# Splitting attention scores into two float32r parts that lie in the two halves of TensorE's array

## The diff under test

Projections of q and k are cut into two float32r parts instead of three bfloat16 ones, and three pairs of parts make 48 rows in place of 112. Heads of even number lie in partitions 0 to 63 of the stacks, heads of odd number in 64 to 127, so that a stack holds two heads in one column block. In a slot, `st` and `mx` now work on heads of opposite parity. The weights' columns are put in another order first (`columns_by_dim`), so that the parts are stored and refilled with fewer, larger transfers. The maxima become one float32r row, transposed straight from `mrow` and placed by ScalarE's queue. Image scores are computed key-major for all heads at once (`ipk`, three pairs of parts) and transposed back (`ipt`). There are three work banks in place of two, one bank for `pv` in place of two, and a new plan of pieces by step. Numerators and denominators are placed from `og` directly, without a round through DRAM. In the prologue most of the first batch's values are computed ahead of the first `mx`.

```diff
     ND = len(TILES)
-    PAIRS = [(0, 0), (1, 0), (2, 0), (0, 1), (1, 1), (0, 2), (1, 2)]
+    PARTS = 2
+    PAIRS = [(0, 0), (0, 1), (1, 0)]
     SR = DH * len(PAIRS)
...
+    MIDDLE = [
+        [("q", 0, 2)],
+        [("q", 0, 1), ("k", 0, 1)],
+        [("mt", 1, 1), ("k", 0, 2)],
+        [("k", 0, 1), ("q", 1, 1)],
+        [("q", 1, 2)],
+        [("k", 1, 2)],
+        [("mt", 2, 1), ("k", 1, 2)],
+        [("pt", 0, 1), ("qk", 2, 2)],
+        [("pt", 1, 1), ("qk", 2, 2)],
...
+    NW = 3
...
+        def columns_by_dim(weights, ordered, t, odd):
+
+            rows = TILES[t][1]
+            n = rows // DH // 2
+            at = slice(128 * t, 128 * t + rows)
+            nch = ordered.shape[1]
+            return (ordered[:, :, at].rearrange("p c (d two h) -> p two c d h", d=DH, h=n)[:, odd],
+                    weights[:, 0:nch, at].rearrange("p c (h two d) -> p two c d h", two=2, d=DH)[:, odd])
...
+        def halves_of(kind, t):
+
+            scratch, rows = scratch_of(kind, t)
+            stack, width = (qst, S) if kind == 0 else (kst, T)
+            pairs_of_heads = slice(t * HT // 2, (t * HT + rows // DH) // 2)
+            for odd in range(2):
+
+                source = scratch[0:PARTS * rows].rearrange("(r two h) s -> two r h s", two=2, h=rows // DH // 2)[odd]
+                for slot, n in ((RUN[kind], PARTS), (AGAIN[kind], 1)):
+                    at = odd * HALF + slot * DH
+                    yield stack[at:at + n * DH, pairs_of_heads, :], source[0:n * DH, :, 0:width]
...
-                    pe.wait_ge(m_parts, NG * b + i + 1)
-                    last = nc.tensor.matmul(bank[0:3 * GH * NT, 0:128], mparts[:, :], idb[:, :], start=True, stop=True)
-                elif kind in ("ips", "ips_first"):
-                    if kind == "ips_first":
-                        pe.wait_ge(kip_in, 16 * len(PAIRS))
-                    for n in range(NT):
-                        for j in range(GH):
-                            h = i * GH + j
-                            last = nc.tensor.matmul(bank[:, (n * GH + j) * NIP:(n * GH + j + 1) * NIP],
-                                                    qst[0:SR, h, n * QT:(n + 1) * QT],
-                                                    kipst[:, h, bass.ds(NIP * b, NIP)],
-                                                    start=True, stop=True)
+                    n = NG * b + i
+                    pe.wait_ge(mx_read, SLOTS * NT * (n + 1))
+                    last = nc.tensor.transpose(bank[0:GH * NT, 0:128], mrow[:, n % 2, :], idf[:, :])
+                elif kind in ("ipk", "ipk_first"):
+                    if kind == "ipk_first" and i == 0:
+                        pe.wait_ge(kip_made, PARTS * ND)
+                    wait_drained(made_in(b), [("q", 0), ("q", 1)] if i == 0 else [("qk", 2)])
+                    tiles = (0, 1) if i == 0 else (2,)
+                    for m, (pq, pk) in enumerate(PAIRS):
+                        for t in tiles:
+                            rows = TILES[t][1]
+                            cols = 128 if rows == 128 else rows // DH * NIP
+                            last = nc.tensor.matmul(bank[0:cols, :], kipb[0:rows, t, pk, b, 0:cols].bitcast(f32r),
+                                                    parts[0:rows, 2 * t, pq, :].bitcast(f32r),
+                                                    start=(m == 0 and t == tiles[0]),
+                                                    stop=(m == len(PAIRS) - 1 and t == tiles[-1]))
+                elif kind in ("ipt", "ipt_first"):
+                    wait_drained(phase, [(kind.replace("ipt", "ipk"), j) for j in range(2)])
+                    for n in (2 * i, 2 * i + 1):
+                        at = n % 2 * H * NIP
+                        nc.tensor.transpose(bank[:, at:at + 128], ipk[:, 0, n * QT:(n + 1) * QT], idf[:, :])
+                        last = nc.tensor.transpose(bank[:, at + 128:at + H * NIP], ipk[0:H * NIP - 128, 1, n * QT:(n + 1) * QT],
+                                                   idf[0:H * NIP - 128, 0:H * NIP - 128])
...
                 bank = wide_bank[j] if wide else st_bank[j % 2]
-                nc.tensor.matmul(bank[0:KT, :], kst[:, h, kt * KT:(kt + 1) * KT], qst[:, h, :],
+                at = j % 2 * HALF
+                nc.tensor.matmul(bank[0:KT, :], kst[at:at + SR + 1, h // 2, kt * KT:(kt + 1) * KT].bitcast(f32r),
+                                 qst[at:at + SR + 1, h // 2, :].bitcast(f32r),
                                  start=True, stop=True).then_inc(st_done, 1)
...
             def mx(b, u, j):
 
                 g, n = u // NT, u % NT
-                h = g * GH + j
+                h = g * GH + (j ^ 1)
                 i = UNITS * b + u * SLOTS + j
                 if n == 0 and j == 0 and g % 2 == 0:
-                    pe.wait_ge(stacked[g // 2], 16 * 2 * len(PAIRS) * (b + 1))
-                if not (isinstance(i, int) and i < 2):
+                    pe.wait_ge(stacked[g // 2], 16 * FILLS * (b + 1))
+                if i >= 2:
                     pe.wait_ge(mx_read, i - 1)
-                nc.tensor.matmul(mx_bank[j % 2][:, 0:T], qst[0:SR, h, n * QT:(n + 1) * QT], kst[0:SR, h, :],
+                at = h % 2 * HALF
+                nc.tensor.matmul(mx_bank[j % 2][:, 0:T], qst[at:at + SR, h // 2, n * QT:(n + 1) * QT].bitcast(f32r),
+                                 kst[at:at + SR, h // 2, :].bitcast(f32r),
                                  start=True, stop=True).then_inc(mx_done, 1)
 
             def pv(b, s):
...
                 g, kt = s // NT, s % NT
                 if kt == 0:
                     pe.wait_ge(values_made, NG * b + g + 1)
-                    earlier = NG * b + g - {0: 1, 1: 3}.get(g, 2)
-                    if not (isinstance(earlier, int) and earlier < 0):
-                        pe.wait_ge(og_made, earlier + 1)
+                    if NG * b + g > 0:
+                        pe.wait_ge(og_made, NG * b + g)
                 pe.wait_ge(exp_done, UNITS * b + (s + 1) * SLOTS)
                 for j in range(GH):
-                    last = nc.tensor.matmul(pv_bank[g % 2][32 * j:32 * (j + 1), :], vaug[:, kt, g * GH + j, :],
+                    last = nc.tensor.matmul(pv_bank[32 * j:32 * (j + 1), :], vaug[:, kt, g * GH + j, :],
                                             P[:, s % 2, j, :], start=(kt == 0), stop=(kt == NT - 1))
                 last.then_inc(pv_done, 1)
...
+            def put_maxima(g, phase, which):
+
+                act.wait_ge(*drained(phase, which))
+                act.dma_start(qst[SR:128:HALF, g * GH // 2:(g + 1) * GH // 2, :].rearrange("o h s -> o (h s)"),
+                              mT[:, :]).then_inc(m_rows, 16)
...
                 if which in PROJ:
 
                     p = PROJ.index(which)
-                    n = NP * b + p
-                    dve.wait_ge(first_part, n + 1)
-                    if not (isinstance(n, int) and n < 2):
-                        dve.wait_ge(parts_made, n if p == 0 else n - 1)
-                    nc.vector.tensor_tensor(resid[:, p % 2, :], bank[:, :], parts[:, p, 0, :],
+                    dve.wait_ge(first_part[p], b + 1)
+                    nc.vector.tensor_tensor(parts[:, p, 1, :].bitcast(f32r), bank[:, :], parts[:, p, 0, :],
                                             ALU.subtract).then_inc(free, 1)
-                    dve.wait_ge(free, tn.uses(which) + 1)
-                    nc.vector.tensor_copy(parts[:, p, 1, :], resid[:, p % 2, :]).then_inc(second_part, 1)
-                    if tn is PRO and p < 2:
-                        dve.wait_ge(second_part, n + 1)
-                        nc.vector.tensor_tensor(parts[:, p, 2, :], resid[:, p % 2, :], parts[:, p, 1, :],
-                                                ALU.subtract).then_inc(parts_made, 1)
...
             def row_max(b, u, j):
 
                 n = u % NT
+                group = NG * b + u // NT
                 i = UNITS * b + u * SLOTS + j
+                if n == 0 and j == 0 and group >= 2:
+                    dve.wait_ge(work_done, done(*phase_of_mt(group - 2)))
                 dve.wait_ge(mx_done, i + 1)
-                nc.vector.tensor_reduce(mrow[:, j * NT + n:j * NT + n + 1], mx_bank[j % 2][:, 0:T],
+                head = j ^ 1
+                at = (head % 2 * 2 + head // 2) * NT + n
+                nc.vector.tensor_reduce(mrow[:, group % 2, at:at + 1].bitcast(f32r), mx_bank[j % 2][:, 0:T],
                                         axis=AX.X, op=ALU.max).then_inc(mx_read, 1)
 
-            def cut_maxima(b, g):
-
-                n = NG * b + g
-                w = GH * NT
-                dve.wait_ge(mx_read, UNITS * b + (g + 1) * NT * SLOTS)
-                nc.vector.tensor_scalar(mparts[:, 0:w], mrow[:, :], -1.0, None, ALU.mult).then_inc(m_step, 1)
-                dve.wait_ge(m_step, 3 * n + 1)
-                nc.vector.scalar_tensor_tensor(out=mres[:, :], in0=mrow[:, :], scalar=-1.0, in1=mparts[:, 0:w],
```

(191 more changed lines are left out.)

832 lines of the change are left out of this document (380 added, 452 removed), and 5 rows, old and new, of the table PLAN.

## The program it belongs to

```python
q = _split_heads(hidden_states @ w_q, HEADS)
k = _split_heads(text @ w_k, HEADS)
v = _split_heads(text @ w_v, HEADS)
out_text = _sdpa(q, k, v)                     # softmax(q k^T / sqrt(16)) v
out_text = _merge_heads(out_text)
mask_ip = _ip_mask(bbox, B, S, hidden_states.dtype)
k_ip = _split_heads(ip_h @ w_k_ip, HEADS)
v_ip = _split_heads(ip_h @ w_v_ip, HEADS)
out_ip = _merge_heads(_sdpa(q, k_ip, v_ip, mask=mask_ip))
out = out_text + IP_SCALE * out_ip
out = out @ w_out + b_out
out = out + residual
```

## The kernel as it stood

| | before |
|---|---|
| median of 3 executions | 475.61 us (475.55 to 480.47) |
| the profiled execution | 471.61 us, of it 469.8 us span |
| TensorE busy | 424.2 us (90%) |
| VectorE busy | 296.9 us (63%) |
| ScalarE busy | 225.2 us (48%) |
| GpSimd busy | 100.3 us (21%) |
| granted TensorE clock, mean | 0.964 |
| waits of `st` for the maxima's rows (DMA) | 14.7 us in 7 waits |
| wait of `mx` for the stacked keys (DMA) | 8.2 us in 1 wait |

### Its profile

One profiled execution on the slowest core, in us unless ns is written; L12 is line 12 of the kernel. 1 busy time (PEld: TensorE's weight loads), 2 busy tenths in 40 slices (PEclk: granted clock), 3 DMA queues, 4 the chain that ended last, 5 costly groups with the idle time before them and its releaser, 6 DMA issues.

```text
span 469.8 us, 6093 instructions
## 1 busy us (share of the span) xinstructions
PE 424.2 (90%) x2116; PEld 171.0 (36%) x2116; DVE 296.9 (63%) x574; ACT 225.2 (48%) x431; POOL 100.3 (21%) x105
## 2 busy tenths in 40 slices
PE   6966869999599979999899999999999799999697
PEld 2433323432244324323444434234444232344124
DVE  4535846666347938576657856777577777766346
ACT  0210125555346736545556646455566576646640
POOL 9120001200012213520013113600031224001630
PEclk9887989999979989999999999999999899999999
DMA  7699993209711981507903962309518733112201
GB/s 235 193 134 203 137 221 66 68 24 142 221 27 53 158 198 32 151 0 133 250 26 70 193 199 83 101 27 147 163 41 124 149 111 83 35 37 92 86 8 56
DMA packets 55547, 52.59 MB, mean 112 GB/s; under 512 B 15196, under 2 KB 48156, under 8 KB 55516
## 3 DMA queue, kind: packets, MB, share of 16 engines
q1 hardware_dynamic: 49564, 47.02, 47.0%
q0 software_dynamic: 3168, 2.52, 2.1%
q10 hardware_dynamic: 2784, 2.66, 2.0%
HBM read 36.47 MB, written 15.45 MB: 111 GB/s over the span
## 4 chain that ended last, share of the span: by engine, by line
PE 69%; DMA 16%; DVE 5%; issue 4%; SPq 3%; ACT 2%; POOL 1%; ACTq 0%; POOLq 0%; DVEq 0%
PE st_bank L604 15%; PE pv_bank L629 14%; PE mx_bank L616 12%; DMA qst<-mT 9%; PE work L532 6%; PE work L522 5%; PE work L563 4%; PE work L517 4%; DMA kst<-parts_scratch 2%; DMA cT<-in_ctx_t_dram 2%; PE work L557 2%; DVE mrow L885 2%; PE work L527 2%; DMA xT<-in_x_t_dram 2%; SPq L329 1%
## 5 line engine op out<-in xcount | busy, mean ns | idle before, releaser
L885 DVE TENSOR_REDUCE mrow<-mx_bank 128x1 f32<-128x504 f32 x320 | 209.5, 677 | 121.2 <-PE mx_bank L616 118.6
L763 ACT ACTIVATE P<-st_bank 126x512 f32<-126x512 f32 x310 | 179.3, 597 | 162.8 <-PE st_bank L604 161.8
L604 PE MATMUL st_bank<-qst,kst 128*126 128x512 bf16 x310 | 126.0, 408 | 18.7 <-DMA qst<-mT 14.7
L616 PE MATMUL mx_bank<-kst,qst 112*128 112x504 bf16 x320 | 123.2, 385 | 13.2 <-DMA kst<-parts_scratch 8.2
L604 PEld LDWEIGHTS st_bank<-qst,kst 128*126 128x126 bf16 x310 | 41.8, 136 | 127.6 <-issue 49.7
L629 PE MATMUL pv_bank<-P,vaug 126*32 126x512 f32 x640 | 87.0, 613 | 0.0
L616 PEld LDWEIGHTS mx_bank<-kst,qst 112*128 112x128 bf16 x320 | 36.8, 115 | 49.2 <-issue 18.7
L532 PE MATMUL work<-wv,cT 128*126 128x320 f32 x128 | 47.1, 450 | 0.0
L1059 POOL TENSOR_TENSOR parts<-resid,parts 128x512 bf16<-128x512 f32 x18 | 20.8, 1156 | 95.8 <-DMA bias<-in_L_xattn_b_out_dram 49.5
L1067 POOL DMA_DIRECT2D den_scratch<-denc x18 | 10.5, 582 | 112.1 <-DVE denc L919 112.1
L522 PE MATMUL work<-cT,wk 128*128 128x512 f32 x64 | 31.8, 593 | 1.3 <-DMA cT<-in_ctx_t_dram 1.3
(11 more groups left out here) (91 smaller groups left out, 302.5 us busy)
## 6 DMA issues: line engine op xcount, KB each, us to landing
parts_scratch<-parts SPq DMA_DIRECT2D x20, 384.0 KB, 9.2
qst<-parts_scratch SPq DMA_DIRECT2D x56, 128.0 KB, 5.4
kst<-parts_scratch SPq DMA_DIRECT2D x56, 126.0 KB, 7.9
og_scratch<-og SPq DMA_DIRECT2D x18, 256.0 KB, 2.3
cT<-in_ctx_t_dram SPq DMA_DIRECT2D x4, 1024.0 KB, 9.8
xres<-in_x_dram SPq DMA_DIRECT2D x4, 640.0 KB, 5.0
out_dram<-ob SPq DMA_DIRECT2D x16, 160.0 KB, 5.6
num<-og_scratch SPq DMA_DIRECT2D x18, 128.0 KB
```

Of the source, the lines that this page charges most:

```text
L604: nc.tensor.matmul(bank[0:KT, :], kst[:, h, kt * KT:(kt + 1) * KT], qst[:, h, :], start=True, stop=True).then_inc(st_done, 1)
L616: nc.tensor.matmul(mx_bank[j % 2][:, 0:T], qst[0:SR, h, n * QT:(n + 1) * QT], kst[0:SR, h, :], start=True, stop=True).then_inc(mx_done, 1)
L763: nc.scalar.activation(P[:, s % 2, j, :], bank[0:KT, :], ACT.Exp, scale=SCALE).then_inc(exp_done, 1)
L885: nc.vector.tensor_reduce(mrow[:, j * NT + n:j * NT + n + 1], mx_bank[j % 2][:, 0:T], axis=AX.X, op=ALU.max).then_inc(mx_read, 1)
```

## On the chip

The kernel now needs 10.2% less time.

| | before | after |
|---|---|---|
| median of the executions | 478.04 us (475.55 to 482.40, 4 runs) | 430.98 us (426.57 to 438.46, 4 runs) |
| ratio to before | | 0.898, 95% interval 0.886 to 0.910 |
| span of the profiled execution | 469.8 us | 428.5 us |
| matmuls, start to start without the named waits | 424.9 us | 407.6 us |
| of these `st` and `mx` | 166.2 us | 130.2 us |

The rows from "matmuls" to "named waits" add up the trace: the distance from each matmul's start to the next one's, less the wait that the trace names ahead of the next.

A forecast was written before the change was run, and what follows sets the result against it. TensorE was taken to set the pace: 475.6 - 66 (scores) - 15 (waits and starved stretch) + 8 (given back) gives about 402 us. Expected was 400 us, between 372 and 438, with chance 0.88 for faster.

The forecast's parts named there:

- A pair of scores at 0.23 us instead of 0.46: `st` and `mx` of a slot on TensorE: float32r at bfloat16 speed, both halves working; 0.22 x 300 = 66 us less.
- Some 8 us given back by the single bank of `pv`, the reordering and tighter coupling: Single `pv` bank, reordering of the weights and tighter coupling to ScalarE were to add some 8 us.
- The image scores change nothing: Image scores on TensorE, 8 us in all: nine wide matmuls and eight transposes a batch were to cost as much.
- Half of 23 us of waits, and 15 us with the starved start: Fewer, larger transfers and ScalarE's queue halve waits for stacks and maxima, shorten the starved 30 to 60 us: about 15 us.
- ScalarE's queue for the maxima: Placing the maxima from ScalarE's queue, with fewer, larger transfers, was to halve the 23 us of waits; no size of its own.
- VectorE and ScalarE stay under TensorE: Steady state: VectorE needs about 0.75 us a slot, below TensorE, which falls from 1.25 to about 1.03.
- The rival, float32r at a quarter of the rate and 580 us: Scores on TensorE: a slot's pair costs 0.86 us, 0.40 more, time about 580 us; chance of slower 0.08.

## Looking back

### Why the prediction was right, and where its terms were off

The forecast was 400 us, 372 to 438, and the time was 430.98: faster, as said, and in the range, but by 31 us less gain than in its likeliest case. Its two mechanisms, scores that run two at a time and fewer waits for transfers, hold. Their sizes do not: it took 66 us off the scores, 15 off the waits and gave 8 back; measured were 36.0, 24.4 and 18.7 (with 40.3 us of waits and 424.9 us of matmuls before, 15.9 and 407.6 after). That the time came out in the range is in part luck: the scores brought 30 us less and other work cost 11 us more than forecast, and the waits made up for 9.

**The main cause of the outcome is that TensorE, which bounds the kernel, no longer waits for transfers, and that its scores run in two halves of the array at once.** Each is worth 20 to 26 us by a run of its own. With the scores put back over the whole array and all else kept, the kernel took 451.8 us instead of 431.0: the halves are worth 20.8 us net. With nothing changed in the kernel before but four of seven refills left out from the second batch on, it took 446.3 us, 0.945 of its time: that refill traffic had cost about 26 us. In the changed kernel the waits on transfers fell from 29.4 to 3.2 us. The clock adds to both: by its means of 0.964 and 0.974, if it is at either 1.2 or 2.4 GHz, TensorE was at the lower level for about 34 us before and 22 after, so that by this estimate up to 6 us of the gain are the clock's.

*A pair of scores at 0.23 us instead of 0.46.* This was the term that was mis-sized. It rested on two conditions, that float32r streams as fast as bfloat16 and that the halves work at once, and both came true: over the whole array float32r scores start every 0.23 us, and `st` and `mx` of a slot start together. But a pair costs 0.33 us. With half the stationary columns it cost 0.28 to 0.29, with half the moving columns 0.22, so 0.11 of the 0.33 is a weight load that does not hide behind the pair ahead. The bfloat16 scores before hid theirs, and the prediction carried that over. It is the work in halves that exposes it, and not float32r: over the whole array float32r loads of 190 ns hide, at 0.23 us from score to score. The Trainium skill's page "TensorEngine Tiling (Array Packing)", section "Theoretical Speedup", gives up to 2 times for a contraction of at most 64; here it was 0.46 to 0.33, 1.4 times.

*Some 8 us given back by the single bank of `pv`, the reordering and tighter coupling.* It was 18.7 us, and from other places. A piece of four values matmuls between two pairs of scores takes 1.28 us, by the distances before it would take 1.08. Of the extra 0.2 us, 0.10 lie behind the change from half-array to whole-array work and 0.09 at the change back. With the scores over the whole array both are gone, and with half the weight load in each score both stay, so they belong to the changes. TensorE comes back to half-array work about twice in a step. The Trainium skill's page "TensorEngine Tiling (Array Packing)", section "Key Properties", says that a change of tiling mode drains TensorE; the 0.09 to 0.10 us at each change agree with that. In the sum over the trace, the matmuls of values, keys and the output projection, which stand at such changes, cost 8.9 us more than before. The single bank of `pv` is not seen: its matmuls sum to 81.5 us, before to 81.3.

*The image scores change nothing.* They cost 6.6 us more, and are the other large part of the 18.7: 8.2 us before, now 8.0 for the wide matmuls and 6.8 for the transposes, which the estimate put at next to nothing.

*Half of 23 us of waits, and 15 us with the starved start.* Under-sized: nearly all waits on transfers went, and between 30 and 60 us TensorE is busy 26.5 us instead of 18.6 (though at a granted clock of 0.74). Which part of the change took away the 8.2 us in which `mx` waited for the stacked keys was not run; with fewer refills from the second batch on it stayed, at 8.4. The prediction gave part of this to ScalarE's queue for the maxima, and that was wrong. With this one step made in the kernel before, the waits for the rows grew from 14.7 to 20.4 us and the time rose by 1.3%. The new plan gave the rows more time in part: of the seven groups of heads whose rows were late before, four now have 1.5 to 4.6 us more from issue to use, and three 0.2 to 1.3 us less. An estimate from the trace before: had the rows taken as long from issue to landing as before, 9.2 of the 14.7 us of waits would have stayed under the new plan. So it is the less busy DMA engines above all, and with four refills left out the waits went without a new plan. One group shows it: the fourth of the second batch was late before, where `st` wanted the rows 5.6 us after their issue, and on time in the changed kernel, where it wanted them after 4.6. The stretch from issue to use in the kernel before (length, engines, granted clock, DMA share, GB/s):

```profile
228.00:235.20 7.20, 5.56 (x41) 2.75 (x39) 3.49 (x6) 3.61 (x7) 0.00 (x0) 1.00 0.87 287
```

and the same group in the changed kernel:

```profile
198.60:203.20 4.60, 4.60 (x22) 1.86 (x21) 3.54 (x6) 2.18 (x5) 1.85 (x3) 1.00 0.26 54
```

Before, a 12 KB transfer stood among refills, stores and loads there, and the score that waited for it started 7.2 us after its issue. SyncE's DMA queue moved 47.0 MB in 47.0% of the engines' time before (0.470 x 469.8 = 221 us), 42.5 MB in 41.0% after (176 us), and 39.2 MB in 37.7% with the four refills left out (167 us). So two parts for three, and the outputs' trip through DRAM that is gone, save almost as much transfer time as those refills (45 us against 54). Which of the two saves more was not run. The number of packets by itself does not decide: the changed kernel with its refills in packets of half the size waited 0.9 us for the rows.

*VectorE and ScalarE stay under TensorE.* Right in the steady state: in 100 us they are busy 64.7 and 58.2, TensorE 99.5. Not right where TensorE runs ahead, as the last section shows.

*The rival, float32r at a quarter of the rate and 580 us* (589 by the prediction's own terms: 475.6 + 120 - 15 + 8), fell: whole-array float32r scores start every 0.23 us.

### What to carry to other kernels

A small transfer on the path to the bottleneck was late here because of what the DMA engines were doing, not because of the queue that it was issued from: cut the bulk traffic around it before moving it. Packing two short contractions into the two halves of the array pays, but count the weight load that is exposed in each pair and the cost of each change to and from whole-array work, and group the work so that there are few changes. Where one engine paces the kernel, take the costs of a matmul from distances between starts, in the neighbourhood in which it will run, and not from a neighbourhood of another mode.

### What the runs showed of the hardware that was not expected

- A float32r score over the whole array starts every 0.23 us (512 columns), as bfloat16 did. In half-array work two run at once, and a pair takes 0.33 us: 0.22 of streaming and 0.11 of weight load, which whole-array work hid.
- A piece of whole-array float32 work between pairs of half-array scores cost 0.2 us more than between whole-array scores: 0.10 in its first interval (0.37 us instead of 0.27) and 0.09 in its last (0.36 instead of 0.27). Half the weight load in the scores changed neither.
- Less work on TensorE can cost its clock. With half the moving columns in the scores, TensorE waited 5.5 us for VectorE, and then ran at 0.50 of the clock, 1.2 GHz, from 138 to 156 us, although busy without a gap from 144 us on. The changed kernel has such a stretch at its start: 0.66 between 40 and 65 us, behind gaps while VectorE makes the first maxima. With a mean granted clock of 0.898 the run with half the moving columns spent by estimate about a fifth of its span at half clock (0.102 / 0.5), and with 11.4 us of further waits lost what the cheaper pairs had saved. So the 66 us that the prediction took off the scores might not have come through whole even at 0.23 us a pair; this was seen in one profiled execution, and no run keeps TensorE filled at that cost.
